# Sparse attention: the mask reads scores from PSUM, takes 296 columns instead of 240, and holds the score banks until then

## The edit

VectorE's mask takes its scores to be compared from the PSUM half of the unit instead of the SBUF copy (the second operand, by which the result of the comparison is multiplied, still comes from the copy). It does 296 of the 1024 columns instead of 240, GpSimd the other 728 instead of 784. Since the PSUM half is now read at the mask, TensorE waits, before it writes the scores of unit n, until `dmask` shows the mask of unit n-2 done; `dmask` starts at R = 5.

```diff
-        CUT = 240
+        CUT = 296
...
                 e.wait_ge(copied, n + 1)
+                e.wait_ge(dmask, n + 1 + R - 2)
                 for c in range(SEQ // BANK):
...
-                    e.scalar_tensor_tensor(w[:, z, 0:CUT], sb[:, z, 0:CUT], m8[:, z, TOPK - 1:TOPK],
+                    e.scalar_tensor_tensor(w[:, z, 0:CUT], pS[:, u % 2, 0:CUT], m8[:, z, TOPK - 1:TOPK],
                                            sb[:, z, 0:CUT], ALU.is_ge, ALU.mult).then_inc(dmask, 1)
```

## What the kernel has to compute

```python
scores = jnp.einsum('bhqd,bhkd->bhqk', q, k) / np.sqrt(hd)
vals, idx = jax.lax.top_k(scores, 16)
sparse = jnp.zeros_like(flat_scores).at[rows, idx.reshape(-1, 16)].set(vals.reshape(-1, 16))
attn = jax.nn.softmax(sparse, axis=-1)      # scores that were not kept count as 0, not as -inf
out = jnp.einsum('bhqk,bhkd->bhqd', attn, v)
# dense attention beside it (one key and value head shared by 4 query heads):
scores = jnp.einsum('bhsd,btd->bhst', Q, Kc) * scale
attn = jax.nn.softmax(scores, axis=-1)
out = jnp.einsum('bhst,btd->bhsd', attn, Vc)
```

## Baseline

| | before |
|---|---|
| median of 3 runs | 4166.76 us (4157.64 to 4169.07) |
| profiled execution, its own time | 4166.44 us |
| its span | 4164.6 us |
| mean granted TensorE clock | 0.848 of full speed |
| TensorE matmul busy | 3166.2 us (76%) |
| VectorE busy | 2951.9 us (71%) |
| ScalarE busy | 2422.5 us (58%) |
| GpSimd busy | 2474.0 us (59%) |

### One profiled run, no edit

The page is one execution under the profiler, slowest core; times in us unless marked ns, Lnnn a source line. Parts: engine busy times, 40 slices in busy tenths (PEclk is TensorE's granted clock), DMA queues, the critical chain, the costliest instruction groups (busy, mean ns, idle before and its releaser), DMA issues. The chain is left out here.

```text
span 4164.6 us, 81759 instructions
## 1 busy us (share of the span) xinstructions
PE 3166.2 (76%) x22888; PEld 2166.6 (52%) x22889; DVE 2951.9 (71%) x5120; ACT 2422.5 (58%) x4263; POOL 2474.0 (59%) x1402
## 2 busy tenths in 40 slices
PE   6847887888777877888788878565777673288899
PEld 3525555555545555555555545454566452277666
DVE  3549999999999999999999999334222354255444
ACT  2238888888888888788888888332333211122211
POOL 3249988988988988888898888602300232400121
PEclk9968888887888888788888888777999786699999
DMA  6460000310000400001300000432322255411342
GB/s 213 166 119 6 6 9 6 53 39 9 7 5 9 71 21 7 6 9 21 71 6 9 6 6 8 141 119 87 110 65 66 91 198 190 139 60 61 102 141 81
DMA packets 214601, 264.36 MB, mean 63 GB/s; under 512 B 29972, under 2 KB 176660, under 8 KB 213972
## 3 DMA queue, kind: packets, MB, share of 16 engines
q1 hardware_dynamic: 172116, 180.45, 15.7%
q0 software_dynamic: 18048, 54.28, 3.8%
q10 hardware_dynamic: 24064, 25.17, 1.9%
HBM read 144.48 MB, written 115.34 MB: 62 GB/s over the span
## 5 line engine op out<-in xcount | busy, mean ns | idle before, releaser
L799 POOL TENSOR_SCALAR at_w<-at_sb,at_m 128x784 f32<-128x784 f32 x512 | 1148.3, 2243 | 248.4 <-DVE at_m L760 239.1
L618 PE MATMUL at_pT<-ident,at_w 128*128 128x128 f32 x5120 | 850.1, 319 | 318.6 <-ACT at_wT L701 288.8
L618 PEld LDWEIGHTS at_pT<-ident,at_w 128*128 128x128 f32 x5120 | 675.9, 162 | 727.3 <-ACT at_wT L701 502.7
L802 POOL TENSOR_TENSOR at_w<-at_w,at_sb 128x784 f32<-128x784 f32 x512 | 949.7, 1855 | 42.7
L681 ACT ACTIVATE at_sb<-at_pS 128x1024 f32<-128x1024 f32 x640 | 670.9, 1049 | 352.1 <-PE at_pS L606 221.2
L701 ACT ACTIVATE at_wT<-at_pT 128x512 f32<-128x512 f32 x1280 | 706.5, 619 | 5.5 <-PE at_pT L618 5.0
L760 DVE MAX8 at_m<-at_cut 128x8 f32<-128x1024 f32 x512 | 628.7, 1228 | 43.6
L737 DVE MAX8 at_m<-at_sb 128x8 f32<-128x1024 f32 x512 | 620.0, 1211 | 48.1 <-ACT at_sb L681 36.8
L691 ACT ACTIVATE at_w<-at_w,at_negm 128x1024 f32<-128x1024 f32 x512 | 597.3, 1167 | 56.4 <-POOL at_w L802 34.3
L755 DVE MATCH_REPLACE8 at_cut<-at_m,at_sb 128x1024 f32<-128x1024 f32 x512 | 618.2, 1207 | 1.9 <-issue 1.8
L608 PE MATMUL at_pS<-at_k,at_q 96*128 96x512 bf16 x1024 | 347.8, 425 | 65.4 <-issue 36.4
(11 more groups left out here) (212 smaller groups left out, 4036.7 us busy)
## 6 DMA issues: line engine op xcount, KB each, us to landing
e_xb<-scr_xs SPq DMA_DIRECT2D x208, 128.0 KB, 2.0
scr_ys<-e_yb SPq DMA_DIRECT2D x176, 128.0 KB, 1.7
at_q<-scr_qP SPq DMA_DIRECT2D x96, 128.0 KB, 5.1
at_k<-scr_kP SPq DMA_DIRECT2D x96, 128.0 KB, 7.4
scr_xs<-pj_zero POOLq DMA_DIRECT2D x18, 512.0 KB, 13.3
scr_o<-at_o ACTq DMA_DIRECT2D x64, 128.0 KB, 1.8
rt_o<-scr_o SPq DMA_DIRECT2D x16, 512.0 KB, 6.9
e_raw<-in_e_w ACTq DMA_DIRECT2D x16, 512.0 KB, 6.3
```

What stands on the lines that cost most here:

```text
L618: m = e.transpose(pT[:, j, (c % 4) * P:(c % 4 + 1) * P], w[:, u % R, c * P:(c + 1) * P], ident[:])
L799: e.tensor_scalar(w[:, z, CUT:], sb[:, z, CUT:], m8[:, z, TOPK - 1:TOPK], None, ALU.is_ge).then_inc(pmask, 1)
L802: e.tensor_tensor(w[:, z, CUT:], w[:, z, CUT:], sb[:, z, CUT:], ALU.mult).then_inc(pmask, 1)
```

## Measured

Change in run time: +16.7%.

The changed kernel takes 4860.65 us (median of 4 runs, 4856.06 to 4865.64); the kernel before took 4164.74 us in the same comparison. The ratio is 1.167, 95% interval 1.165 to 1.169: slower by 696 us. The profiled execution has a span of 4854.3 us against 4164.6, and a mean granted TensorE clock of 0.745 against 0.848. VectorE is busy 3006.0 us, ScalarE 2459.7, GpSimd 2348.5, TensorE's matmuls 3544.0.

What follows compares the result with a forecast made beforehand. The prediction took VectorE to set the pace in the sparse attention stage, with the new wait adding stalls: 4167 + 497 (two stalls a block) + 40 (TensorE's order and clock) - 11 (cheaper masks) = 4693 us, range 4620 to 4790.

Steps and rivals of the forecast that it cites:

- That VectorE would lose its lead: Sparse attention stage: VectorE, busy 576 of 600 us and never waiting for scores, loses that lead through TensorE's new wait.
- Where it would wait: In every block of five units the wait fails to fit twice: at the dense unit and at the step following it.
- The size of the two stalls: 1.8 us at the dense unit, 2.06 us behind it: 3.9 us in each of 128 blocks, 497 us.
- 40 us more set aside: Steps that just fit: TensorE's transposes, output products or lower-clock matmuls sometimes in the way, some 40 us, an estimate.
- That the waits at the other units would fit: Sparse units: signals, scores and copy take 2.06 us, which just fits in VectorE's 2.49 us of other work.
- That the mask would get cheaper by 11 us: VectorE's mask: 296 columns with a PSUM operand take some 467 ns against 489, 11 us over 512 masks.
- That GpSimd's shorter part would buy nothing: GpSimd's two passes lose 56 columns each, some 0.29 us a unit, but VectorE isn't waiting for it.
- The strongest case for the other side: Scores and copies find room behind each mask, also around the dense unit; only shorter masks on both engines count: 4150 us.

## Afterwards

### Why the prediction was right in its direction and too low in its size

**The cause.** The change costs 696 us (4861 against 4165), and the wait that it adds to TensorE brings all of it. TensorE may write the scores of unit n only when VectorE has masked unit n-2, which VectorE does one step before it needs unit n. Until then scores and their copies had run ahead of VectorE, the bottleneck; now VectorE waits for them. With nothing but that wait added to the kernel before, the time was 4859 us. With only the wider mask added it was 4172 us.

**That VectorE would lose its lead: right.** The forecast was that VectorE, busy 576 of 600 us, would begin to wait for scores and copies. It is now busy 453 of 600, and 618 of the 690 us by which the span grew are idle time in front of its two kinds of first step of a unit (the first MAX8 of a sparse unit, the maximum of a dense one).

**Where it would wait: right for nearly all of it.** The prediction named two places in each block of five units: the dense unit, whose scores are the longest, and the sparse unit behind it, because the dense step has no second search that would cover its wait. In the changed kernel's trace they show 2.61 and 2.44 us of idle time in two typical blocks. With the wait put only at these two places the kernel took 4873 us, the whole loss.

**The size of the two stalls: this step failed.** They were put at 1.8 and 2.06 us, together 497 us over 128 blocks, with 40 us more set aside for the lower clock and everything else in TensorE's way. The stalls were built on durations read from single rows of the trace before: dense scores 2.85 us, sparse ones 0.60. In the changed kernel dense scores take 3.78 us and the sparse ones behind them 1.03, right in the path from the mask to the next step. That is 0.93 + 0.43 = 1.36 us a block, 174 us over 128 blocks.

The larger part of this comes from the new wait. It takes TensorE's work away: TensorE's matmuls run 0.22 us in a stretch of 2 while it waits, the granted clock falls from 1.00 to 0.50, and in the stage as a whole it is 0.68 against 0.84. The 2.85 us were near the average of the kernel before, 2.86, in which 50 of the 128 dense units already ran at the lower clock throughout, at about 3.8 us; now nearly all do. A smaller part is a misreading. The 0.60 us belong to a sparse unit further on in the block. The one right behind a dense unit was slow before the change already, in 76 of 128 blocks, as here:

```profile
1930.96 1.06 PE L608 MATMUL at_pS<-at_k,at_q 96*128 96x512 bf16 x2
```

Its average was 0.88 us before and is 1.03 now, so some 0.28 of the 0.43 us were there before the change.

That the clock acts on the time was tested. With eight transposes, whose result nothing uses, given to TensorE ahead of the wait in four units of five, the granted clock was 0.91, dense scores took 1.98 us, and the time fell from 4861 to 4594 us. These 267 us are not the clock's share of the loss, since the clock then stood above that of the kernel before (0.95 against 0.84 in the same stretch) and the transposes take time themselves. The Trainium skill, in "TensorE: Matmul & The Clock Gate", section "HAM oscillation — how this bites in real kernels", describes the same chain, with waits for transfers in place of a mask: idle TensorE, lower clock, a cold start of the next group. The trace here agrees, 1.00 to 0.50 ahead of the dense scores.

An estimate from the trace adds up to the 618 us that were measured: 497 forecast for the two stalls; 174 more for the scores' durations; some 31 less, because the three signals in a path take 0.36 us and not 0.44, and VectorE's other work ahead of the dense maximum 2.57 and not 2.49; some 54 less, because in one block of four the division at a tile's end covers part of the dense stall (0.94 instead of 2.61 us); and 38 more at the second unit of the block. That gives 624. Beside the 618, VectorE stands 34 us more in front of the division (48.7 us against 14.5), and the masks cost 11 us more. The last 27 us of the 690 were not taken apart.

**That the waits at the other units would fit: nearly right where they stand, wrong as a reason to count them as free.** VectorE has 2.49 us of work between the mask and its next step there, enough for 2.06 us of scores and copy. In the changed kernel it waits there only at the second unit of the block, some 0.3 us on average. But with the wait at the second, third and fourth unit only, the kernel took 4455 us, 292 more than before, and 282 us of its idle time lay at the dense unit and the unit behind it, where no wait was put. A covered wait keeps the scores from running ahead: dense scores came 5.2 us ahead of their maximum instead of 8.1, with transposes in TensorE's queue in front of them. In the changed kernel this adds nothing: with the wait at the dense unit and behind it alone the whole loss was there.

**That the mask would get cheaper by 11 us: wrong, it cost 11 us more.** It was to fall from 489 to 467 ns, by the price of another operation with a PSUM operand. It takes 510 ns, and with 296 columns read from SBUF it takes 511: the operand's place makes no difference to a mask that nothing disturbs. The Trainium skill says as much in "VectorE: DVE Perf Modes", section "The perf-mode tier table (the rule you actually need)": an fp32 operation on two tensors has the same slowest rate from SBUF and from PSUM. The trace agrees for this three-operand form. The mistake was to carry the fixed part of one group, 0.16 us, to another, where 510 ns less 296 columns at 1.04 ns leave 0.20. And the 489 ns to be beaten were the mean of undisturbed masks of some 450 ns and of slowed ones, as the last section shows.

**That GpSimd's shorter part would buy nothing: right.** The wider mask alone, with GpSimd's two passes shortened to 2104 and 1737 ns, took 4172 us against 4163: slower by 9, not faster.

**The strongest case for the other side was 4150 us, if there were room for scores and copies behind every mask.** There is none behind the mask that is followed at once by the next search, and no run with the wait came near it. How much the place of the mask matters is shown by the changed kernel with the mask ahead of VectorE's first search: the stalls fell to 0.60 and 1.53 us, the idle time in front of the two first steps from 681 to 284 us. The time fell only to 4671 us, since the search then waits for its own results, 0.46 us more in each step of a sparse unit.

### What to carry to other kernels

A buffer that is held longer is paid for by the lead of the engine that fills it: compute, for every kind of step in the loop, what the consumer still has to do between the release and the moment when it needs the next content, and take the step with the least, not the average. A wait that is covered where it stands can still use up the lead that a longer step later needs. Price the refill at the clock that TensorE will have after the new wait, and from the row of that very step: here that was 3.78 instead of 2.85 us, and with TensorE kept at work 1.98.

### What the runs showed of the hardware that was not expected

Work that does nothing can pay. 4096 more transposes, 591 us of matmuls, made a kernel 267 us faster, by lifting the granted clock from 0.745 to 0.912 while TensorE would have stood idle.

The mask's operands matter when GpSimd is reading too. From SBUF, 240 columns took 447 ns at the least, but up to 1171 in the kernel with the wait alone, with a mean of 561. With one operand in PSUM, 296 columns took 504 to 518 ns in all 512 masks. One slow case, with GpSimd's pass over two tensors around it, and one beside its pass over one tensor:

```profile
1902.48 1.85 POOL L803 TENSOR_TENSOR at_w<-at_w,at_sb 128x784 f32<-128x784 f32 x1
1903.51 1.08 DVE L747 SCALAR_TENSOR_TENSOR at_w<-at_sb,at_m 128x240 f32<-128x240 f32 x1
...
1911.59 2.24 POOL L800 TENSOR_SCALAR at_w<-at_sb,at_m 128x784 f32<-128x784 f32 x1 [7.26 <-DVE at_m L761]
1912.42 0.45 DVE L747 SCALAR_TENSOR_TENSOR at_w<-at_sb,at_m 128x240 f32<-128x240 f32 x1
```

The second mask kept its 0.45 us because it started late in the pass, not because the pass reads one tensor. In the kernel before, 511 of the 512 masks start within the pass over one tensor. The 228 that start 0.33 to 0.69 us into it are slowed, to as much as 842 ns, and all end 1.17 to 1.20 us after its start. Those that start 0.73 us or more into it take 447 to 463 ns. Beside the pass over two tensors the slowed masks of the kernel with the wait alone end 2.10 to 2.12 us after its start. So a mask with both tensors in SBUF is held up to a point within GpSimd's pass: as an estimate from these ends, 0.7 us into the 2.24 us of the one pass, and 1.7 us into the 1.85 us of the other. With 296 columns from SBUF no mask was slowed, since none started earlier than 0.77 us into the pass. With one operand in PSUM, 96 masks of the changed kernel start 1.15 to 1.43 us into the pass over two tensors and none is slowed.

"SBUF — State Buffer" in the Trainium skill, section "Who interferes with whom", says that a VectorE instruction with two SBUF inputs contends with a GpSimd one that reads SBUF, and that one with at most one SBUF input, outside the modes that use both ports, doesn't. Both agree with these masks: 0.88 to 1.17 us beside the pass over two tensors with both inputs in SBUF, 0.52 with one in PSUM. The section calls the ports an exclusive lock; here the hold ended well before GpSimd's pass over one tensor did, and the measurement decides. The profile's times for GpSimd are rough, and no run was made for this alone. In the kernel before the slowed masks cost little: mean 489 ns against some 450, so little was to be had from the PSUM operand from the start.
